# The last stage of a vision-transformer tower: loops written out, epsilon on GpSimd, the statistics instruction between mixing and lower half

## What was changed

All six loops of `combine` become `one_by_one`, which writes every step out. The addition of epsilon goes from VectorE to GpSimd, which takes over the wait on `c_final`. On VectorE the order within a step changes from mix(t), lower half(t-1), `bn_stats`(t-2), `bn_aggr`(t-2), epsilon(t-2) to mix(t), `bn_stats`(t-2), lower half(t-1), `bn_aggr`(t-2). `bn_stats`(t-2) waits for `c_down` t-1, that is for `down`(t-2); `down`(t-1) waits for `c_mT_lo` t, that is for lower half(t-1). TensorE's code is not changed but for its loop.

```diff
+def one_by_one(step, n):
+
+    for t in range(n):
+        step(t, t % 4, t // 4)
...
-                in_fours(act, step, N, 3)
+                one_by_one(step, N + 3)
...
                         nc.vector.scalar_tensor_tensor(mixed[u][:, :], pair_g[place][:, 1, :],
                                                        share[1][:, bass.ds(t, 1)], first[u][:, :],
                                                        ALU.mult, ALU.add).then_inc(s["c_mixed"], 1)
+                    if on(t - 2, N):
+                        first_statistics(t - 2, (place - 2) % 4)
                     if on(t - 1, N):
                         wait(dve, s["c_mT_hi"], t)
                         wait(dve, s["c_down"], t - 2)
                         nc.vector.tensor_tensor(mT_lo[1 - u][:, :], ps_m[1 - u][:, :], mT_hi[1 - u][:, :],
                                                 ALU.subtract).then_inc(s["c_mT_lo"], 1)
                     if on(t - 2, N):
-                        statistics(t - 2, (place - 2) % 4)
-
-                def statistics(t, place):
-                    u = place % 2
+                        statistics(t - 2, u)
+
+                def first_statistics(t, place):
+
                     wait(dve, s["c_down"], t + 1)
-                    nc.vector.bn_stats(stats[u][:, :], ps_y[place][:, :]).then_inc(s["c_var"], 1)
+                    nc.vector.bn_stats(stats[place % 2][:, :], ps_y[place][:, :]).then_inc(s["c_var"], 1)
+
+                def statistics(t, u):
+
                     wait(dve, s["c_var"], 2 * t + 1)
-                    wait_apart(dve, s["c_final"], t - 1)
+                    wait_apart(dve, s["c_rstd"], 2 * t - 2)
                     nc.vector.bn_aggr(mv[u][:, :], stats[u][:, :]).then_inc(s["c_var"], 1)
-                    wait_apart(dve, s["c_var"], 2 * t + 2)
-                    nc.vector.tensor_scalar(rstd[u][:, :], mv[u][:, 1:2], EPS, None, ALU.add).then_inc(s["c_eps"], 1)
-
-                in_fours(dve, step, N, 2)
+
+                one_by_one(step, N + 2)
...
                 def root(t, u):
+                    wait(pool, s["c_final"], t - 1)
+                    wait_apart(pool, s["c_var"], 2 * t + 2)
+                    nc.gpsimd.tensor_scalar(rstd[u][:, :], mv[u][:, 1:2], EPS, None, ALU.add).then_inc(s["c_eps"], 1)
                     wait_apart(pool, s["c_eps"], t + 1)
                     nc.gpsimd.tensor_tensor(rstd[u][:, :], rstd[u][:, :], neg_half[:, :],
                                             ALU.pow).then_inc(s["c_rstd"], 1)
...
-                in_fours(pe, step, N, 1)
+                one_by_one(step, N + 1)
```

More of the change, by code:

```diff
@@ L1946, in store @@
                                  final[u][:, :]).then_inc(s[f"c_out{u}"], 16)
-                in_fours(sp, step, N, OUT_BACK)
+                one_by_one(step, N + OUT_BACK)
                 for u in range(2):
@@ L2020, in root @@
                                             ALU.mult, ALU.mult).then_inc(s["c_rstd"], 1)
-                in_fours(pool, step, N, 2)
+                one_by_one(step, N + 2)
             @block.tensor
```

## The program it belongs to

```python
for e in range(E):
    ...
    g = a * jax.nn.sigmoid(b)
    eo = jnp.einsum('bth,dh->btd', g, Wo) + bo
    out = out + eo * comb[..., e:e + 1]
...
h = _layernorm(h + out)        # eps = 1e-05, over the last axis of 256
```

## The kernel as it stood

| | before |
|---|---|
| time, median of 3 runs (lowest to highest) | 1490.09 us (1489.91 to 1492.01) |
| the profiled execution's own time | 1490.34 us |
| its span | 1488.4 us |
| first and last `c_mixed` of the stage start at | 1398.4 us, 1478.3 us |
| busy in 1445 to 1465 us (20 us): PE, DVE, ACT, POOL | 19.41, 16.42, 13.17, 6.86 us |
| granted clock of TensorE there | 1.00 |
| mean busy share of the DMA engines there | 0.89, 256 GB/s |
| the epsilon instruction on VectorE (L2003), 32 of them | 4.9 us, 154 ns each |

### One profiled run, no edit

The page is one execution under the profiler, slowest core; times in us unless marked ns, Lnnn a source line. Parts: engine busy times, 40 slices in busy tenths (PEclk is TensorE's granted clock), DMA queues, the critical chain, the costliest instruction groups (busy, mean ns, idle before and its releaser), DMA issues. The chain is left out here.

```text
span 1488.4 us, 38465 instructions
## 1 busy us (share of the span) xinstructions
PE 1264.4 (85%) x13834; PEld 920.9 (62%) x13889; DVE 1028.9 (69%) x2122; ACT 781.4 (53%) x1486; POOL 492.9 (33%) x610
## 2 busy tenths in 40 slices
PE   5799999995866577999999999999851799999698
PEld 3577777774333356888878788888630344444376
DVE  4888888886888655777777777777649344444377
ACT  3355555553965444555555555555520465656365
POOL 2233333330735401122121221212114366666233
PEclk9899999997975599999999999999965799999899
DMA  7020200000000265433334444343327133333585
GB/s 305 2 87 2 87 2 2 2 2 1 0 0 0 104 141 143 115 94 94 97 94 106 109 108 109 97 121 94 97 74 318 65 131 134 131 134 129 175 248 182
DMA packets 176273, 146.48 MB, mean 98 GB/s; under 512 B 139904, under 2 KB 149248, under 8 KB 174976
## 3 DMA queue, kind: packets, MB, share of 16 engines
q1 hardware_dynamic: 165904, 115.15, 26.5%
q0 software_dynamic: 9216, 28.32, 5.6%
q10 hardware_dynamic: 1008, 0.98, 0.2%
HBM read 91.47 MB, written 52.95 MB: 97 GB/s over the span
## 5 line engine op out<-in xcount | busy, mean ns | idle before, releaser
L1242 POOL TENSOR_TENSOR normed<-probs,inv 128x512 f32<-128x512 f32 x64 | 66.7, 1042 | 430.6 <-DVE inv L1326 430.6
L1341 DVE TENSOR_TENSOR oT_lo<-ps_o,oT_hi 64x256 bf16<-64x256 f32 x256 | 108.0, 422 | 98.0 <-ACT oT_hi L1207 95.4
L85 PE MATMUL ps_p<-h1T_hi,wqkv_hi 128*128 128x256 bf16 x512 | 142.2, 278 | 7.7 <-DVE h1T_lo L1271 6.2
L86 PE MATMUL ps_p<-h1T_lo,wqkv_hi 128*128 128x256 bf16 x512 | 141.2, 276 | 0.0
L87 PE MATMUL ps_p<-h1T_hi,wqkv_lo 128*128 128x256 bf16 x512 | 141.1, 276 | 0.0
L1801 ACT COPY ps_eu<-bias_e 128x1024 f32 x72 | 73.1, 1017 | 90.2 <-DVE g L1838 81.0
L1162 ACT COPY qkv<-ps_p 64x512 f32<-64x512 f32 x128 | 73.5, 575 | 88.8 <-PE ps_p L87 88.1
L1877 PE MATMUL ps_eu<-we_hi,xT_hi 128*128 x288 | 110.3, 383 | 7.3 <-issue 3.5
L1207 ACT CAST oT_hi<-ps_o 64x256 bf16<-64x256 f32 x256 | 93.7, 366 | 38.9 <-PE ps_o L1465 36.6
L1877 PE MATMUL ps_eu<-we_hi,xT_lo 128*128 x286 | 109.2, 382 | 0.8
L1877 PE MATMUL ps_eu<-we_lo,xT_hi 128*128 x272 | 104.0, 382 | 0.0
(11 more groups left out here) (288 smaller groups left out, 3750.1 us busy)
## 6 DMA issues: line engine op xcount, KB each, us to landing
value_rows<-v_tok SPq DMA_DIRECT2D x128, 128.0 KB, 2.5
v_in<-value_rows SPq DMA_DIRECT2D x32, 512.0 KB, 4.1
pair_g<-gated_rows SPq DMA_DIRECT2D x32, 512.0 KB, 4.6
patches<-patches_in SPq DMA_DIRECT2D x3, 3072.0 KB, 10.4
ew_f<-we_in SPq DMA_DIRECT2D x16, 512.0 KB, 4.6
expert_weights<-ew_hi SPq DMA_DIRECT2D x17, 256.0 KB, 2.0
expert_weights<-ew_lo SPq DMA_DIRECT2D x17, 256.0 KB, 2.4
qkv<-fold_in SPq DMA_DIRECT2D x2, 2048.0 KB, 18.1
```

Source lines behind the costliest of these rows:

```text
L85: nc.tensor.matmul(out, sh, mh, start=first and k == 0, stop=False)
L86: nc.tensor.matmul(out, sh, ml, start=False, stop=False)
L1341: ins = nc.vector.tensor_tensor(lo[q, pp], src[64 * pp:64 * pp + 64, ip], hi[q, pp], ALU.subtract)
```

## Expected

The prediction took a ring of down, bn_stats and lower half to bound each tile at 3.04 us against 2.52, 31 x 0.52 = 16 us more; 1490.1 + 16 + 0.3 gave about 1507 us, range 1501 to 1514.

## Measured

The kernel now needs 1.3% more time.

| | before | after |
|---|---|---|
| median (lowest to highest, 4 runs each) | 1490.42 us (1489.91 to 1492.01) | 1510.84 us (1508.76 to 1511.93) |
| ratio to before, 95% interval | | 1.0132 (1.0116 to 1.0148) |
| span of the profiled execution | 1488.4 us | 1508.0 us |
| its `bn_stats` instructions, first and last start | 1405.5, 1483.5 us | 1405.5, 1503.0 us |

The change costs 20.4 us. The two traces reach the first `bn_stats` of the stage at the same time, 1405.5 us, and all of the difference in span, 19.6 us, arises behind it. With the unrounded starts, the 31 tiles that follow take (1502.98 - 1405.45) / 31 = 3.146 us each, against 2.517 us: 31 x 0.629 = 19.5 us. From the last `bn_stats` to the end of the span are 5.02 us against 4.89, another 0.1.

The account below looks back on a forecast made before the run.

Parts of the forecast that it names:

- a ring that the new order closes: On TensorE and VectorE: down, statistics and lower half follow each other once for every tile; slower 0.93.
- The size of the ring: Down, bn_stats and mT_lo with their starts: 3.04 us for a tile against 2.52.
- the forecast's own terms: 1490.1 us, 16 us more from 31 x 0.52, and 0.3 us for the last tile's chain: about 1507 us.
- TensorE's start behind the lower half: Waking TensorE once mT_lo is written: about 0.05 us, an estimate from the 0.04.
- The down product: On TensorE, from its first pass to the end of its last matmul: 1483.47 - 1481.57 = 1.90 us.
- The other terms: On VectorE: 0.04 us to the statistics, bn_stats 0.43 less an overlap of about 0.06, mT_lo 0.68.
- fit into the waits: Mixing, bn_aggr, the transposes and the loads were to fit while engines wait in each tile's turn; no size given.
- The end with epsilon on GpSimd: At the end of the stage, epsilon on GpSimd adds some 0.3 us to the last tile's chain.
- The fear that an idling TensorE gets a lower clock: TensorE, idle for a quarter of each turn, might be granted a lower clock, putting the time above the forecast.
- Late code: The written-out code might arrive late, putting the time above the forecast; no size given.
- the other side: Wait for down already met at bn_stats, only lighter VectorE seen: 2.36 us a tile, about 1485 us; faster 0.04.

## Looking back

### Why the prediction was right, and which steps missed

The main cause of the 20.4 us is a ring that the new order closes. The prediction said so: `bn_stats` of tile t-2, placed ahead of the lower half of tile t-1, waits for the end of the down product of t-2, and the next down product cannot start before that lower half is written. The rows show a turn of 3.14 us, against 2.52 us a tile before, and 31 turns make 19.5 of the 19.6 us of the two spans. Four runs bear it out. Moving that instruction alone in the kernel before made it 1515.39 us (ratio 1.0161). Putting it back in the changed kernel made that 1490.95 us (0.9999). Leaving it in its new place but for a tile that had long been finished made 1487.76 us (0.9980). Leaving 0.44 us of matmuls out of the ring shortened each turn by 0.43 us.

- The size of the ring was forecast as 3.04 us and measured as 3.14. Over 31 tiles that is 3 of the 4 us between the forecast 1507 and the measured 1510.84 (the forecast's own terms, 1490.1 + 16 + 0.3, add up to 1506.4). Two terms were small. TensorE's start behind the lower half was put at 0.05 us, by the 0.04 that VectorE needs behind a matmul; it is 0.11. The down product was taken as 1.90 us from a tile where TensorE came to it without a pause; started after a wait it takes 1.97, with 0.50 us from the first pass to the first bf16 matmul in place of 0.43. The other terms held: 0.04 us to `bn_stats`, 0.35 against 0.37 to the lower half, 0.67 against 0.68 for it.
- That mixing, `bn_aggr`, the transposes and the loads fit into the waits held: in the changed kernel VectorE has 1.2 us to spare before `bn_stats`, and the normalising never waits for a store.
- The end with epsilon on GpSimd was put at 0.3 us and is 0.1.
- The fear that an idling TensorE gets a lower clock did not come true: with 15.65 of 20 us busy in place of 19.41, its granted clock stayed at 1.00. Late code can't be read as a cost either: the turns are even at 3.14 us, and all loops are written out in the run of 1490.95 us too.
- The step that failed is the other side: that the lighter VectorE, without the ring, would do a tile in about 2.36 us, 1485 us in all. With `bn_stats` put back and all else as changed, a tile took 2.57 us and the kernel 1490.95. The forecast saw only VectorE, 2.43 us from one mixing to the next without a gap. But the kernel before was also held by its stores: with two output tiles, the normalising waited for a store seven times, 7.3 us in all, and with `bn_stats` put back it still did so five times, 6.6 us. Where it did not, two tiles took 5.00 us, as long as a chain takes that runs from the mixing over `bn_aggr`, GpSimd's instructions, the normalising and the first row to the mixing of two tiles on. Moving epsilon to GpSimd had made this chain 0.34 us longer (from the start of `bn_aggr` to that of the power, GpSimd's inverse root, 0.70 us in place of 0.59; the power itself 0.78 in place of 0.55). That this chain sets the pace is read from the rows; no run shortened it. With four output tiles as well, the waits for a store were gone and the kernel took 1488.90 us, 2.49 us a tile, half of this chain's 4.99.
- So loops and epsilon together bought nothing with the old order and two output tiles. The gain with four output tiles (ratio 0.9989) and that with the statistics three tiles back (0.9980) are not theirs alone. What four output tiles would bring in the kernel before, and what loops and epsilon are each worth, was not tried.

### What to carry to other kernels

Before an instruction is moved ahead of another on an in-order engine, write down what it waits for and what the one now behind it releases; if the two meet on another engine, add up that ring, its starts included: if it is the longest, it is the period of the step, however idle the engines look (here 3.14 us, with VectorE idle for 1.2 of them). An instruction that reads another engine's result can stand early if it is for a tile whose result is long there, here one tile further back (1487.76 us). And before an engine without gaps is lightened, add up the rings beneath it: here they allowed 2.49 us a tile, and 2.57 with the waits for a store, where 2.52 was the price.

### What the runs showed of the hardware

TensorE started later in an engine loop. With `bn_stats` moved alone, in the kernel that still had its loops, TensorE began the down product 0.33 to 0.35 us after the lower half's end in three of four looped steps (once 0.51), about 0.20 us in the fourth, and 0.10 or 0.11 us in the steps written out behind the loop; the turns were 3.41, 3.27 and 3.14 us. Where nobody waits for it, this doesn't show: the kernel before, with its loops, is as fast as the one with written-out loops and `bn_stats` behind the lower half (ratio 0.9999). Which part of a looped step takes the time, the wait or the address, stays open.

A GpSimd instruction that began while the mixing on VectorE was under way took longer. In the changed kernel, epsilon over 128x1 took 0.22 us when it began with the mixing, which reads two tiles in SBUF, and more when the mixing was under way (timeline of GpSimd):

```profile
1441.41 0.75 POOL L2026 TENSOR_SCALAR c_rstd<-c_mv 128x1 f32<-128x1 f32 x1 [1.33 <-issue]
...
1444.55 0.22 POOL L2026 TENSOR_SCALAR c_rstd<-c_mv 128x1 f32<-128x1 f32 x1 [1.24 <-issue]
```

The first began 0.09 us into the mixing of 1441.32 and ended at 1442.16, 0.09 us after it; the second began in the same 0.01 us as the mixing of 1444.55. All 22 that began 0.08 us or more into a mixing took 0.35 to 0.75 us and ended 0.07 to 0.09 us after it, and the seven that began within 0.01 us of its start took 0.22. The Trainium skill, SBUF — State Buffer, "SBUF: two separate sides", says that a VectorE instruction with two SBUF inputs and a GpSimd instruction that reads SBUF exclude each other for the whole instruction, whichever starts first. The rows agree with it where GpSimd began 0.08 us or more behind the mixing. The other way round they do not. In the run with four output tiles the power on GpSimd (the inverse root, 128x1) was under way when the mixing of 1442.51 began, and that mixing took 0.75 us, as every other there did to 0.01 us:

```profile
1442.25 0.57 POOL L2027 TENSOR_TENSOR c_rstd<-c_rstd,neg_half 128x1 f32<-128x1 f32 x1
```

The wait cost nothing in the changed kernel, where the ring of the down product is longer, but it is a part of the 4.99 us for two tiles in the run with four output tiles: there the power took 0.78 us when it began during a mixing and 0.57 when it began ahead of one.
